# First chunk's operands of two long attentions cleared and loaded during the stage ahead

**Trace summary.** How to read it: one execution, slowest core, us unless ns; L and a number is a source line. 1 busy time by engine, 2 the same in 40 slices (tenths; PEclk the granted TensorE clock), 3 DMA queues, 4 the chain that set the end, 5 groups by cost and what they waited for, 6 DMA issues and landing times. The chain is left out here.

```text
span 3771.5 us, 39647 instructions
## 1 busy us (share of the span) xinstructions
PE 3289.8 (87%) x12829; PEld 1553.9 (41%) x12829; DVE 2516.0 (67%) x4237; ACT 1806.9 (48%) x2812; POOL 1189.1 (32%) x1011
## 2 busy tenths in 40 slices
PE   7799998999987599967999788887888779989999
PEld 5422224444443255433544233333333335664443
DVE  6788874443347577645444699999999965556544
ACT  4266672444435255533333576767667633312221
POOL 3211110000002222200000598988989850130000
PEclk7699998999987699978899789988999888989999
DMA  3222201000002533110000343334433310000000
GB/s 108 74 68 63 64 30 29 1 0 1 1 29 59 134 92 88 57 31 1 1 1 24 115 155 135 146 135 146 146 135 147 135 61 26 3 1 1 0 1 23
DMA packets 112326, 232.11 MB, mean 62 GB/s; under 512 B 27589, under 2 KB 82267, under 8 KB 94619
## 3 DMA queue, kind: packets, MB, share of 16 engines
q1 hardware_dynamic: 108026, 228.02, 18.2%
q0 software_dynamic: 4096, 1.59, 0.2%
HBM read 191.46 MB, written 34.87 MB: 60 GB/s over the span
## 5 line engine op out<-in xcount | busy, mean ns | idle before, releaser
L1175 DVE TENSOR_REDUCE a_top<-a_sc 128x1 f32<-128x512 f32 (+3 forms) x1024 | 546.8, 584 | 154.1 <-PE a_sc L1052 88.5
L2278 POOL TENSOR_TENSOR a_g<-a_g,a_spread 128x1024 f32<-128x1024 f32 x256 | 599.6, 2360 | 65.4 <-DVE a_g L2215 65.4
L2215 DVE TENSOR_TENSOR_SCAN a_g<-a_decay,a_drive 128x512 f32<-128x512 f32 x512 | 588.7, 1205 | 0.0
L1133 ACT ACTIVATE a_prob<-a_st 128x1024 f32<-128x1024 f32 (+2 forms) x512 | 422.9, 864 | 288.0 <-PE a_st L1069 189.8
L1995 PE MATMUL a_y<-a_g,ident 128*128 128x512 f32 x1024 | 494.0, 624 | 46.9 <-POOL a_g L2278 43.7
L708 DVE TENSOR_TENSOR f_s<-f_a,f_spread 128x512 f32<-128x512 f32 x392 | 269.4, 687 | 382.9 <-PE f_y L550 172.0
L541 PE MATMUL f_hid<-h,f_w 128*128 128x512 f32 x784 | 406.0, 600 | 0.0
L550 PE MATMUL f_y<-f_s,f_w 128*128 128x512 f32 x784 | 401.7, 595 | 1.6 <-DVE f_s L708 1.6
L1049 PE MATMUL a_sc<-a_k,a_q 96*128 96x512 bf16 (+3 forms) x1024 | 309.9, 356 | 37.7 <-DMA a_k<-a_k_rows 32.8
L1995 PEld LDWEIGHTS a_y<-a_g,ident 128*128 128x128 f32 x1024 | 200.8, 200 | 333.2 <-issue 250.4
L2119 ACT ACTIVATE a_decay<-a_delta,a_capped_a 128x512 f32<-128x512 f32 x512 | 332.3, 711 | 10.0 <-DVE a_g L2215 9.3
(11 more groups left out here) (384 smaller groups left out, 4953.2 us busy)
## 6 DMA issues: line engine op xcount, KB each, us to landing
a_spread<-a_bc_rows SPq DMA_DIRECT2D x128, 1024.0 KB, 4.6
a_q<-a_q_rows SPq DMA_DIRECT2D x192, 96.0 KB
a_pv_rows<-a_pv_sb SPq DMA_DIRECT2D x64, 256.0 KB, 2.0
a_k<-a_k_rows SPq DMA_DIRECT2D x288, 32.0 KB
a_k<-a_k_rows SPq DMA_DIRECT2D x288, 16.0 KB
a_num<-a_pv_rows SPq DMA_DIRECT2D x16, 256.0 KB, 3.6
a_q_rows<-p_qp SPq DMA_DIRECT2D x24, 128.0 KB
a_q_rows<-a1q_qp SPq DMA_DIRECT2D x24, 128.0 KB
```

The lines of the kernel that those rows point to most:

```text
L1133: nc.scalar.activation(prob[w % 2][:, j, 0:width(kp)], st[:, j % 2, 0:width(kp)], ACT.Exp, scale=a.scale).then_inc(s.exp_done, 1)
L1175: nc.vector.tensor_reduce(top[:, t, n:n + 1], sc[:, slot(4 * n + t) % 3, 0:w], AX.X, ALU.max).then_inc(s.maxed, 1)
L2215: nc.vector.tensor_tensor_scan(g[:, n % 8, k, way], decay[:, n % 4, k, way], drive[:, k, way], 0.0, ALU.mult, ALU.add).then_inc(scanned, 1)
L2278: nc.gpsimd.tensor_tensor(g[:, n % 8, :, :], g[:, n % 8, :, :], spread[:, pair % 4, 2 + n % 2:3 + n % 2, :].to_broadcast([P, H2, L]), ALU. ...
```

**Starting point.**

| | us |
|---|---|
| median of three runs | 3768.69 |
| the profiled execution: its own time | 3773.65 |
| the profiled execution: its span | 3771.5 |
| first loads of the first attention issued at | 147.57 |
| first loads of the second attention issued at | 1243.04 |
| busy over the span: TensorE, VectorE, ScalarE, GpSimd | 3289.8, 2516.0, 1806.9, 1189.1 |
| waits of TensorE for the loaded keys, both attentions (2 waits) | 32.8 |
| waits of TensorE for the split maxima (23 waits) | 18.5 |

**Computes.**

```python
probs = softmax(einsum('bsnd,btnd->bnst', q4, k4) * scale, axis=-1)
a_dot = einsum('bnst,btnd->bsnd', probs, v4)
```

**Patch.** The first chunk's three buffers (q0, k0, v_in0) are allocated ahead of the projection block and kept through the attention. GpSimd clears both q0 and k0 at the start of the projection block (in the second attention after the first two copies of h). SyncE, after the stores of chunk 3 to 6 of the projection, issues the twelve loads of one group of heads of chunk 0, and in chunk 3 ahead of them the load of the values. In the second attention's projection the SyncE loop is unrolled, and the block no longer waits for the stores of the odd chunks: SyncE, ScalarE and VectorE do that inside the attention, where two row buffers and one output buffer lie on memory that these stores read.

```diff
+def clear_first(S, pool, a):
+    s, n = S.at, a.KVH // 4
+    for g in range(4):
+        pool.memset(a.q[:, 4 * g:4 * g + 4, :].bitcast(F32), 0.0).then_inc(s.q_ready, 1)
+        pool.wait_ge(s.q_ready, 4 * s.calls + g + 1)
+        pool.memset(a.k[64:P, n * g:n * g + n, :].bitcast(F32), TWO_ONES).then_inc(s.k_ready, 1)
+        pool.wait_ge(s.k_ready, 4 * s.calls + g + 1)
+
+def load_heads(S, sp, a, q, kk, b, g, landed):
+    n = a.KVH // 4
+    for i in range(3):
+        r = 3 * DH * i
+        sp.dma_start(q[r:r + 3 * DH, 4 * g:4 * g + 4, :],
+                     a.q_rows[4 * g:4 * g + 4, :, chunk(b)].rearrange("h r n -> r h n")).then_inc(landed, 16)
+        for j in range(3):
+            sp.dma_start(kk[r + DH * j:r + DH * j + DH, n * g:n * g + n, :],
+                         a.k_rows[n * g:n * g + n, DH * i:DH * i + DH, chunk(b)].rearrange("h r n -> r h n")
+                         ).then_inc(landed, 16)
+
+def load_first(S, sp, a, c, stored):
+    s = S.at
+    if c == 3:
+        sp.wait_ge(S.pj.stored[0], stored)
+        sp.dma_start(a.v_in[:, :, :], a.v[chunk(0), :].rearrange("(t p) c -> p t c", p=P)).then_inc(s.v_loaded[0], 16)
+    if 3 <= c < 7:
+        g = c - 3
+        sp.wait_ge(s.q_ready, 4 * s.calls + g + 1)
+        sp.wait_ge(s.k_ready, 4 * s.calls + g + 1)
+        load_heads(S, sp, a, a.q, a.k, 0, g, s.stack[0][g])
...
-        max_row = [sb(f"max_row{k}", [16, L], BF16) for k in range(2)]
-        pv_sb = [sb(f"pv_sb{k}", [P, L]) for k in range(2)]
+        max_row = [a.last_q[0:16, k, :] if a.rows_stored else sb(f"max_row{k}", [16, L], BF16) for k in range(2)]
+        pv_sb = [sb("pv_sb0", [P, L]), a.last_v if a.rows_stored else sb("pv_sb1", [P, L])]
...
-            for g in range(4):
-                load(0, g, 0, first=True)
-            load_v(0, 0, first=True)
+            for landed, value in a.rows_stored:
+                sp.wait_ge(landed, value)
...
-            for g in range(4):
-                nc.gpsimd.memset(q[0][:, 4 * g:4 * g + 4, :].bitcast(F32), 0.0).then_inc(s.q_ready, 1)
...
-            for g in range(4):
-                n = KVH // 4
-                nc.vector.memset(kk[0][64:P, n * g:n * g + n, :].bitcast(F32), TWO_ONES).then_inc(s.k_ready, 1)
...
                 store_parts(sp, a.k_rows, c, kp[k], s.stored[k])
+                load_first(S, sp, a, c, 2 * STORES)
...
-                with sp.Fori(0, NB // 2) as i:
-                    for k in range(2):
-                        c = 2 * i + k
...
+                for c in range(NB):
+                    k = c % 2
...
+                    store_parts(sp, a.k_rows, c, kp[k], pj.stored[k])
+                    load_first(S, sp, a, c, s0 + 2 * STORES)
+                sp.wait_ge(pj.stored[0], s0 + STORES * (NB // 2 + 1))
+                a.rows_stored = [(pj.stored[1], s0 + STORES * (NB // 2 + 1))]
```

More of the change, by code:

```diff
@@ L786, in new_attention @@
     a.scale = float(DH) ** -0.5
+    a.rows_stored = []
     a.q_rows = nc.dram_tensor(f"{name}_q_rows", (H, 3 * DH, T), BF16).ap()
@@ L822, in attention_semaphores, with first_buffers @@
     S.setup_primes += [(s.maxed, 3), (s.exp_done, 2), (s.pv_done, 2), (s.evacuated, 2)]
+def first_buffers(nc, S, a, ctx):
+    a.q = ctx.enter_context(nc.sbuf_tensor(f"{a.name}_q0", [P, H, L], BF16))
+    a.k = ctx.enter_context(nc.sbuf_tensor(f"{a.name}_k0", [P, a.KVH, L], BF16))
+    a.v_in = ctx.enter_context(nc.sbuf_tensor(f"{a.name}_v_in0", [P, TC, a.KVH * DH], F32))
+def clear_first(S, pool, a):
[25 more added lines that the diff above has]
+        load_heads(S, sp, a, a.q, a.k, 0, g, s.stack[0][g])
 def attend(nc, S, a):
@@ L841, in ps @@
             return ctx.enter_context(nc.psum_tensor(f"{a.name}_{name}", shape, F32))
-        q = [sb(f"q{k}", [P, H, L], BF16) for k in range(2)]
-        kk = [sb(f"k{k}", [P, KVH, L], BF16) for k in range(2)]
-        v_in = [sb(f"v_in{k}", [P, TC, KVH * DH]) for k in range(2)]
+        q = [a.q, sb("q1", [P, H, L], BF16)]
+        kk = [a.k, sb("k1", [P, KVH, L], BF16)]
+        v_in = [a.v_in, sb("v_in1", [P, TC, KVH * DH])]
         v = [sb(f"v{k}", [P, TC, KVH, 32]) for k in range(2)]
@@ L899, in load @@
             def load(b, g, k, first=False):
[L900 to L904, removed]
+                if not first:
                     sp.wait_ge(s.st_done, (nB + b - 2) * 32 + 8 * g + 8)
                 alone(sp, S)
[L908 to L917, removed]
+                load_heads(S, sp, a, q[k], kk[k], b, g, s.stack[k][g])
             def store(b, g):
@@ L964, in _ @@
         def _(pool):
-            for g in range(4):
-                nc.gpsimd.memset(q[0][:, 4 * g:4 * g + 4, :].bitcast(F32), 0.0).then_inc(s.q_ready, 1)
[L967 to L974, removed]
+            if a.causal:
+                nc.gpsimd.memset(mask_q[:, :], 0.0).then_inc(s.step, 1)
+                nc.gpsimd.memset(mask_k[:, :], 0.0).then_inc(s.step, 1)
+                pool.wait_ge(s.step, 4 * s.causal + 2)
+                nc.gpsimd.affine_select(out=mask_q[:, :], in_=mask_q[:, :], compare_op=ALU.is_ge, fill=MASKED,
+                                        base=0, pattern=[[-1, P]], channel_multiplier=1).then_inc(s.step, 1)
+                nc.gpsimd.affine_select(out=mask_k[:, :], in_=mask_k[:, :], compare_op=ALU.is_ge, fill=MASKED,
+                                        base=0, pattern=[[1, P]], channel_multiplier=-1).then_inc(s.step, 1)
             nc.gpsimd.memset(max_part[:, :, :, :], 0.0).then_inc(s.max_step, 1)
@@ L1151, in body @@
                         evacuate(b - 1, 3)
+            for landed, value in a.rows_stored:
+                act.wait_ge(landed, value)
             steps(act, body)
@@ L1156, in _ @@
         def _(dve):
-            for g in range(4):
-                n = KVH // 4
-                nc.vector.memset(kk[0][64:P, n * g:n * g + n, :].bitcast(F32), TWO_ONES).then_inc(s.k_ready, 1)
             def copy_rows(b, g):
                 dve.wait_ge(s.max_turned, 4 * (nB + b) + g + 1)
+                if b == 0 and g == 0:
+                    for landed, value in a.rows_stored:
+                        dve.wait_ge(landed, value)
                 if not (isinstance(b, int) and b == 0 and call == 0 and g < 2):
@@ L1223, in layer0_attention @@
     KV = a.KVH * DH
+    held = ExitStack()
+    first_buffers(nc, S, a, held)
     with ExitStack() as ctx:
@@ L1242, in layer0_attention @@
     attend(nc, S, a)
+    held.close()
     combine(nc, S, a, S.x, S.w_dot[:, 0:1])
@@ L1428, in _ @@
         def _(pool):
+            clear_first(S, pool, a)
             for c in range(NB):
@@ L1616, in pattention @@
         if a is not None:
-            qf, kf, vf = ([sb(f"{n}f{k}", [P, L]) for k in range(2)] for n in "qkv")
-            qp, kp = ([sb(f"{n}p{k}", [P, 3, L], BF16) for k in range(2)] for n in "qk")
+            qf, kf = ([sb(f"{n}f{k}", [P, L]) for k in range(2)] for n in "qk")
+            vf = [sb("vf0", [P, L]), a.last_v]
+            qp, kp = ([sb(f"{n}p0", [P, 3, L], BF16), last] for n, last in (("q", a.last_q), ("k", a.last_k)))
             q_rest, k_rest = sb("q_rest", [P, L]), sb("k_rest", [P, L])
@@ L1630, in _ @@
             def _(sp):
-                with sp.Fori(0, NB // 2) as i:
-                    for k in range(2):
-                        c = 2 * i + k
[L1634 to L1645, removed]
+                for c in range(NB):
+                    k = c % 2
+                    sp.wait_ge(pj.copied, 3 * (pc + c) + 6)
+                    sp.dma_start(a.v[chunk(c), :].rearrange("(t p) n -> p t n", p=P),
+                                 vf[k][:, :].rearrange("p (t n) -> p t n", t=TC)).then_inc(pj.stored[k], 16)
+                    sp.wait_ge(pj.q_parts, pc + c + 3)
+                    store_parts(sp, a.q_rows, c, qp[k], pj.stored[k])
+                    sp.wait_ge(pj.k_parts, pc + c + 3)
+                    store_parts(sp, a.k_rows, c, kp[k], pj.stored[k])
+                    load_first(S, sp, a, c, s0 + 2 * STORES)
+                sp.wait_ge(pj.stored[0], s0 + STORES * (NB // 2 + 1))
+                a.rows_stored = [(pj.stored[1], s0 + STORES * (NB // 2 + 1))]
         @block.gpsimd
@@ L1665, in _ @@
             copy_h(1)
+            if a is not None:
+                clear_first(S, pool, a)
             for c in range(NB):
@@ L1836, in layer1_attention, with kept @@
         layer_norm_twice(nc, S, S.x, S.h, g)
+        held = ExitStack()
+        first_buffers(nc, S, a, held)
+        def kept(n, shape, dt=F32):
+            return held.enter_context(nc.sbuf_tensor(f"a1q_{n}", shape, dt))
+        a.last_v = kept("vf1", [P, L])
+        a.last_q, a.last_k = kept("qp1", [P, 3, L], BF16), kept("kp1", [P, 3, L], BF16)
         pattention(nc, S, "a1q", g, keys[:, :], [values[:, n, :] for n in range(3)], [1, 1, 1], a=a)
         attend(nc, S, a)
+        held.close()
         combine(nc, S, a, g)
```

**Estimate beforehand.** It took a serial stretch of clear, load and land, with TensorE and VectorE idle, to bound both attentions' starts. Gains of 7.0 + 1.9 + 4.9 + 8.4 = 22.2 us, less about 1, net 21, gave 3748 us, range 3741 to 3758.

**Effect.** The edit hardly moved the run time (-0.49%).

The changed kernel took 3752.40 us (median of five runs, 3745.54 to 3754.07) where the kernel before took 3768.69 us: 16.3 us less. The ratio is 0.9951, with a 95% interval of 0.9935 to 0.9966; the quotient of the two medians, 0.9957, lies inside it. The profiled execution has a span of 3752.1 us, 19.4 us under the 3771.5 us of before. That is one execution each, so the next lines share out 19.4 us and not 16.3: the one before took 5.0 us more than its median, the one after 1.5 us more.

A forecast was written before the change was run, and what follows sets the result against it.

The forecast's parts named there:

- first scores of the first attention 7.0 us sooner: First attention's start: with operands in place, first scores start at about 146.6 and not 153.63, a gain of 7.0 us.
- 1.9 us of the 2.38 us wait for the split maxima: First attention: TensorE waits 2.38 us because GpSimd stands behind values loaded last; 1.9 us of it is gained.
- 8.4 us of the 9.24 us wait in the second attention: Second attention: values reach GpSimd some 8 us after its maxima; early values take 8.4 us of TensorE's 9.24 us wait.
- the second attention starts 4.9 us sooner: Second attention's start: scores at 1244.5, not 1249.40, after 4 us of added loads and 1.2 us waiting for causal masks.
- the prediction's way to no gain: Loads between stores delay the second projection's end some 10 us, each attention's maxima trips grow 5 us: about 3768 us.
- about 1 us against it: Loss set against the gains: GpSimd's clears beside VectorE in the projections, and DMAs on the maxima's round trip through HBM.
- the copied constant rows and chunk 1's loads now fall on the round trip of the maxima: Both attentions: these DMAs now fall on the maxima's trip through HBM; their cost is within the about 1 us loss.
- the first attention's two terms: First attention: 7.0 us from its earlier start and 1.9 us from the wait for the split maxima.
- the allowance: The about 1 us for clears and DMAs, taken from the sum of 22.2 us to give net 21 us.

**Why the prediction was right in its total and wrong in some of its parts.**

Forecast were 3748 us with a range of 3741 to 3758; 3752.4 us were measured. The main cause of the 16.3 us is that both attentions began with TensorE idle, and of that idle time two pieces were taken away. The first attention's start, clears and loads before any score, gave 7.45 us (first scores at 146.18 and not at 153.63 us). In all four kernels with that start changed the first scores begin at 146.2 to 148.4 us, in the three without at 153.6 to 155.6. GpSimd's split of the row maxima, which stood behind values that were loaded last, gave 8.33 us in the second attention and 2.31 us in the first. That the values' order does this is shown by a run of its own: with nothing but the values' load moved to the front, the time from the first scores to TensorE's use of the split maxima fell by 8.35 and 2.31 us, the same as with the whole change.

Point by point:

- Forecast: first scores of the first attention 7.0 us sooner, since VectorE and not SyncE closes the block ahead. Right, 7.45 us.
- Forecast: 1.9 us of the 2.38 us wait for the split maxima, as VectorE needs part of the time. Right but for this part: 2.31 us were gained and no wait was left.
- Forecast: 8.4 us of the 9.24 us wait in the second attention. Right, 8.33 us.
- Forecast: the second attention starts 4.9 us sooner, because the last twelve loads hold SyncE for only 4 us and the wait for landing is gone. This step failed. The way from the start of the projection to the first scores grew by 1.87 us. The wait behind the last stores did fall, by 8.06 us. But the stores came 6.97 us later against the last split of the keys, as the loads of two groups, and not of one, piled up where the last two chunks' stores come close together, and each DMA of a group also took a little longer to issue (the twelve from 1227.89 to 1232.79, 4.9 us). With the SyncE loop unrolled but no loads in the projection these stores followed the split by 2.35 us, so the loads themselves cost 8.4 us (10.73 less 2.35) and not 4. With the loads put behind chunks 1 to 4, it was 2.36 us again, and the first scores came 7.5 us sooner. Together with the later split (2.96 us) the stores came 9.9 us later from the start of the projection: the 10 us of the prediction's way to no gain. Its second half, round trips of the maxima 5 us longer, did not come. A slip of sum is in the forecast too: 1239.5 and 4 are 1243.5 and not 1243.3.
- Forecast: about 1 us against it, for GpSimd's clears beside VectorE and for DMAs on the round trip. The clears were mis-sized. Eight clears of 0.95 us at the start of the second projection made its first split of keys 3.7 us later. Doing them twice made that one later by another 3.3 us. The last split was 2.96 us later; how much of this is the clears' and how much the loads' between the stores is not shown, since twice the clears made the last split no later (113.15 and 113.70 us from the start). The first projection paid nothing: its last operation on VectorE starts at 143.44 us, where it started at 143.58.
- Forecast, in the same 1 us: the copied constant rows and chunk 1's loads now fall on the round trip of the maxima (from TensorE's use of the split maxima, through HBM and back, to the first scores of the second kind, computed with the maxima in place). Right for chunk 1's loads, wrong for the copies, and the trip became shorter and not longer. Before, the four copies were issued 4.1 and 7.0 us ahead of the trip, and chunk 1's loads, which wait for them to land, began 5.9 and 8.1 us into it. Now the copies are issued 13.2 and 10.6 us ahead and have landed at the latest 3.0 us before the trip begins and 2.0 us after, and chunk 1's loads run beside it. It fell from 9.09 to 8.52 us and from 11.45 to 9.84 us. With only the values moved, the copies were issued 2.1 and 0.0 us ahead of it, and it took 11.13 and 12.91 us; with copies and chunk 1's loads held back until after it, 6.75 and 6.21 us.

In the first attention the later groups of chunk 0 gained as well: the fifth group's split starts at 205.00 us and not at 216.82, 11.82 us sooner, 2.06 us beyond the 9.76 of the first split. With only the values moved, 0.8 us of that attention's 2.31 us were left at its fifth split, and the whole kernel came only to a ratio of 0.9989 (0.9977 to 1.0001).

So the total came near since errors cancelled, and that was luck. The forecast for the second attention's start, clears included, was too good by 6.8 us. Against that stood 2.73 us that the first attention and what follows it won behind its first split and 0.45 us behind the second attention's, which the sum did not have, some 0.9 us of the first attention's two terms, and the allowance, which was 1.2 us (22.2 less 21). The rest of the difference between the span's 19.4 us and the median's 16.3 us is scatter between executions: the profiled one of the kernel before took 5.0 us more than its median, that of the changed kernel 1.5 us more, and the changed kernel's five went from 3745.54 to 3754.07 us.

What the moved clears and loads of the second attention are worth can be said too, up to its first scores of the second kind. With that attention cleared and loaded at its own start again, values first, the time from the start of its projection to these was 148.61 us, and 148.51 us with the whole change (the record of the first matmul is missing there; with it, it would be about 148.1). The start was 3.3 us later with the whole change and the round trip 3.4 us shorter. So where this kernel gains in the second attention, it gains by the values' order: the hidden loads, as they are placed here, add 0.1 to 0.5 us. Placed behind chunks 1 to 4 they brought it to 139.89 us. That kernel took 3745.74 us, a ratio of 0.9935 (0.9922 to 0.9948), an interval that overlaps the changed kernel's.

**What to carry to other kernels.**

Look at what an engine waits for in its own order, and not only at the longest wait: here GpSimd had the maxima some 8 us before it might use them, since a padded copy of values that landed last stood ahead of the split (that row's wait fell from 9.24 to 0.88 us). When loads are hidden behind stores of the stage ahead, put them where the issuing engine has slack, not in the last intervals, where the stores that close the block come close together; each DMA cost that engine 0.3 us and more here, and 24 of them delayed these stores by 8.4 us. And a round trip through HBM on the critical path was as long as the DMA work beside it made it, 6.2 to 13.3 us here, so it is worth having bulk copies over before it starts. Putting them off behind it helped in one attention (its last split came 3.8 us sooner) and not in the other, where the 6.7 us won at the first trip were gone by the sixth split.

**What the runs showed of the hardware that was not expected.**

- A small store and load through HBM (12 rows of 512 bf16 values, out and back, with the turning ahead and the scores behind it) took 6.2 us with no copies or loads beside it and 12.9 us beside four copies of constant rows within SBUF, though GpSimd issues the one and SyncE the other. Where the copies were done 2.0 us into it or sooner, and loads of the next chunk ran beside it, it took 8.4 to 9.8 us. The Trainium skill, page "DMA: Bandwidth & Descriptors", section "Issuing engines are not separate DMA queues", says that DMAs of all issuing engines run on the same 16 DMA engines and interleave; the two trips agree.
- GpSimd clears that only write stretched VectorE's short tensor_scalar operations from 0.17 to 0.89 us, nearly to the length of one clear (0.95 us).
- TensorE's clock rose later where the clears were. In these windows (columns: stretch and its length, busy us and counts of TensorE, weight loads, VectorE, ScalarE and GpSimd, granted clock, DMA share, GB/s) of the kernel before and then of the changed one, each from the start of the second projection, the clock is half (1.2 GHz) or near it in the first 10 us of both, but full (2.4 GHz) in the next 10 us only before:

```profile
1123.20:1133.20 10.00, 8.52 (x19) 4.20 (x20) 5.55 (x21) 6.33 (x27) 1.77 (x3) 0.54 0.00 0
1133.20:1143.20 10.00, 7.93 (x36) 4.44 (x34) 6.38 (x28) 7.19 (x32) 0.00 (x0) 1.00 0.00 0
```

```profile
1110.70:1120.70 10.00, 7.21 (x13) 3.19 (x14) 6.86 (x15) 5.10 (x20) 9.13 (x11) 0.50 0.00 0
1120.70:1130.70 10.00, 8.13 (x21) 4.39 (x21) 5.18 (x24) 5.17 (x24) 0.20 (x1) 0.70 0.00 0
```

TensorE was busy for 7.21 us of the first stretch beside the clears, where it had been for 8.52 us. The other traces agree. In the three further kernels without clears in this projection the clock was 0.56 and then 1.00, in the further one with one set 0.50 and then 0.67, and with the set done twice 0.50, 0.50 and then 0.88. That the clears delay the rise is thus shown by repeating them; that they do it through the slower VectorE, which leaves TensorE less busy, is argued from these rows.
